# A new order table for the five engines of a fused decoder layer

### What does this kernel compute?

```python
Q = (x @ Wq + bq), K = (x @ Wk + bk), V = (x @ Wv + bv)      # 32 query heads, 8 key/value heads of 8
attn = softmax(Q K^T / sqrt(8)); x = layernorm(x + (attn V) @ Wo + bo)
# WKV scan over the 256 time steps, k = x, v = ctx, state (p, q, o)
no = max(o, u + kt); A = exp(o - no); E = exp(u + kt - no); y = (A*p + E*vt) / (A*q + E)
no2 = max(w + o, kt); A2 = exp(w + o - no2); E2 = exp(kt - no2); p, q, o = A2*p + E2*vt, A2*q + E2, no2
x = layernorm(x + y)
logits = x @ gate_w; rw = top_2(logits)
y = square(relu(x @ up_w)) @ down_w + (x @ expert_weight) * rw.sum()
x = layernorm(x + (layernorm(y) * gamma + beta))
```

### What was edited?

Every row of `AT` gets new ticks; the number of steps, their instructions, buffers and semaphores stay. The diff is cut to some rows, and rows of many ticks to their first line (in the first place of a row stands batch, chunk or group 0; in `load` the places are the loads `x_cols` 1, 2, 3, `x` 0, `ctx` 0, `post`, `up`, `x` 1, `ctx` 1, `down`, `x` 2, `ctx` 2, `x` 3, `ctx` 3).

```diff
@@ -47,169 +47,169 @@
-        "k": (1, 55, 127, 302),
...
-        "q0": (2, 77, 146, 362),
...
-        "q1": (10, 135, 192, 332),
...
-        "score_max": (30, 31, 40, 42, 47, 50, 52, 53, 64, 66, 74, 82, 84, 93, 96, 103, 105, 113, 122, 124, 129, 131,
-                      140, 141, 149, 153, 163, 166, 172, 181, 188, 196, 203, 207, 217, 225, 228, 237, 244, 250, 258,
...
-        "max": (32, 41, 44, 48, 49, 51, 63, 65, 70, 73, 76, 83, 85, 97, 98, 104, 114, 116, 123, 130, 138, 139, 142,
...
-        "load": (39, 54, 75, 80, 112, 156, 266, 267, 536, 579, 613, 641, 659, 660),
...
-        "kv": (-1, 68, 128, 303),
...
-        "m0": (71, 170, 276, 387, 533, 694, 852, 992),
...
-        "mt0": (72, 176, 277, 405, 534, 695, 853, 993),
...
-        "score_exp": (87, 89, 101, 102, 108, 110, 133, 136, 145, 150, 154, 165, 168, 174, 183, 186, 198, 201, 210,
-                      211, 221, 227, 235, 246, 254, 256, 265, 269, 281, 286, 295, 299, 306, 311, 320, 328, 340, 345,
...
-        "exp": (88, 100, 106, 107, 111, 132, 134, 147, 148, 158, 167, 173, 175, 184, 185, 187, 199, 202, 219, 223,
...
-        "v": (90, 248, 577, 908),
...
-        "pv0": (117, 229, 354, 469, 621, 782, 927, 1077),
...
-        "up0": (571, 723, 902, 940, 1146, 1186, 1258, 1305),
...
-        "down0_0": (654, -1, 1045, -1, 1205, -1, 1293, -1),
...
-        "nor3": (1059, 1081, 1219, 1267, 1301, 1331, 1338, 1350),
...
-        "store": (1060, 1147, 1225, 1320, 1337, 1339, 1340, 1351),
...
+        "k": (2, 38, 118, 302),
...
+        "q0": (3, 74, 141, 367),
...
+        "q1": (6, 129, 198, 323),
...
+        "score_max": (30, 32, 44, 45, 54, 58, 61, 63, 65, 69, 71, 77, 79, 85, 90, 94, 102, 106, 114, 116, 123, 126,
+                      134, 137, 149, 152, 163, 168, 174, 181, 191, 193, 204, 207, 219, 222, 233, 242, 251, 255, 262,
...
+        "max": (36, 40, 47, 53, 56, 60, 62, 64, 67, 72, 75, 80, 84, 89, 93, 98, 109, 111, 117, 120, 127, 132, 138,
...
+        "load": (1, 34, 76, 146, 153, 196, 221, 240, 382, 416, 420, 424, 450, 868),
...
+        "kv": (-1, 43, 124, 307),
...
+        "m0": (68, 165, 289, 394, 526, 699, 854, 995),
...
+        "mt0": (70, 171, 291, 398, 529, 702, 862, 997),
...
+        "score_exp": (82, 88, 92, 96, 101, 122, 125, 133, 136, 148, 151, 162, 169, 177, 180, 190, 192, 203, 206, 218,
+                      223, 232, 241, 250, 258, 261, 270, 275, 283, 286, 299, 305, 308, 318, 327, 330, 343, 348, 359,
...
+        "exp": (86, 91, 95, 100, 104, 128, 131, 139, 142, 155, 158, 166, 173, 179, 185, 194, 199, 210, 213, 226, 231,
...
+        "v": (87, 257, 573, 919),
...
+        "pv0": (108, 236, 353, 476, 609, 781, 929, 1083),
...
+        "up0": (576, 729, 904, 941, 1153, 1189, 1254, 1306),
...
+        "down0_0": (652, -1, 1044, -1, 1205, -1, 1289, -1),
...
+        "nor3": (1060, 1113, 1207, 1282, 1308, 1335, 1344, 1350),
...
+        "store": (1065, 1118, 1210, 1287, 1310, 1339, 1345, 1351),
...
```

More of the change, by code:

```diff
@@ L88, in decoder_layer @@
-        "load": (39, 54, 75, 80, 112, 156, 266, 267, 536, 579, 613, 641, 659, 660),
[L89 to L94, removed]
-        "kv": (-1, 68, 128, 303),
-        "m0": (71, 170, 276, 387, 533, 694, 852, 992),
-        "mt0": (72, 176, 277, 405, 534, 695, 853, 993),
-        "qs0": (-1, 78, 169, 379),
@@ L99, in decoder_layer @@
-        "mc0": (86, 197, 278, 429, 550, 701, 854, 1009),
-        "score_exp": (87, 89, 101, 102, 108, 110, 133, 136, 145, 150, 154, 165, 168, 174, 183, 186, 198, 201, 210,
[6 rows of a table removed]
-        "exp": (88, 100, 106, 107, 111, 132, 134, 147, 148, 158, 167, 173, 175, 184, 185, 187, 199, 202, 219, 223,
[19 rows of a table removed]
-        "start": (162,),
[7 rows of a table removed]
-        "att": (243, 426, 538, 588, 749, 938, 1064, 1187),
-        "att_e": (247, 427, 546, 600, 752, 955, 1065, 1197),
-        "xbo": (260, 280, 307, 624, 706, 929, 930, 1200),
[30 rows of a table removed]
-        "unit": (463, 643, 797, 881, 998, 1142, 1195, 1272),
@@ L169, in decoder_layer @@
-        "raw": (465, 640, 798, 880, 997, 1128, 1194, 1274),
[42 rows of a table removed]
-        "store": (1060, 1147, 1225, 1320, 1337, 1339, 1340, 1351),
+        "k": (2, 38, 118, 302),
+        "q0": (3, 74, 141, 367),
+        "k1": (4, 48, 161, 334),
+        "kr": (5, 52, 176, 354),
+        "vc": (7, -1, -1, -1),
+        "qh0": (9, 81, 157, 381),
+        "qr0": (12, 97, 202, 389),
+        "k2": (8, 57, 216, 361),
+        "k3": (10, 143, 370, 595),
+        "q1": (6, 129, 198, 323),
+        "qh1": (16, 140, 217, 341),
@@ new lines, in decoder_layer @@
+        "qr1": (20, 164, 224, 347),
+        "qc10": (21, 200, 259, 708),
+        "ksel": (11, 13, 15),
+        "qm0": (14, 105, 208, 397),
+        "ql0": (17, 110, 272, 401),
+        "qm1": (29, 183, 243, 358),
+        "ql1": (33, 187, 265, 366),
+        "qsel0": (19, 22, 23),
+        "qsel1": (24, 26, 28),
+        "kev": (18, 37),
+        "qsel2": (27, 35, 42),
+        "qev": (25, 31, 46, 55),
+        "score_max": (30, 32, 44, 45, 54, 58, 61, 63, 65, 69, 71, 77, 79, 85, 90, 94, 102, 106, 114, 116, 123, 126,
[6 rows of a table added]
@@ new lines, in decoder_layer @@
+        "max": (36, 40, 47, 53, 56, 60, 62, 64, 67, 72, 75, 80, 84, 89, 93, 98, 109, 111, 117, 120, 127, 132, 138,
[7 rows of a table added]
+        "load": (1, 34, 76, 146, 153, 196, 221, 240, 382, 416, 420, 424, 450, 868),
+        "clear_k": (-1, 59, 170, 249),
+        "clear_q": (-1, 83, 230, 315),
+        "clear_v": (-1, 147, 189, 197),
+        "qc12": (39, 215, 274, 444),
+        "qc11": (41, 188, 248, 719),
+        "parts0": (66, 159, 269, 385, 512, 688, 829, 986),
+        "kv": (-1, 43, 124, 307),
+        "m0": (68, 165, 289, 394, 526, 699, 854, 995),
@@ new lines, in decoder_layer @@
+        "mt0": (70, 171, 291, 398, 529, 702, 862, 997),
+        "qs0": (-1, 78, 150, 374),
+        "mc0": (73, 175, 294, 400, 531, 704, 865, 1000),
+        "score_exp": (82, 88, 92, 96, 101, 122, 125, 133, 136, 148, 151, 162, 169, 177, 180, 190, 192, 203, 206, 218,
[6 rows of a table added]
+        "exp": (86, 91, 95, 100, 104, 128, 131, 139, 142, 155, 158, 166, 173, 179, 185, 194, 199, 210, 213, 226, 231,
[19 rows of a table added]
+        "start": (245,),
[7 rows of a table added]
+        "att": (244, 407, 534, 597, 750, 946, 1061, 1194),
+        "att_e": (252, 411, 543, 601, 753, 950, 1064, 1197),
@@ L213, in decoder_layer @@
+        "xbo": (253, 280, 309, 629, 691, 913, 1013, 1206),
[30 rows of a table added]
+        "unit": (468, 638, 777, 874, 1029, 1137, 1193, 1275),
+        "raw": (478, 632, 790, 866, 1026, 1142, 1200, 1277),
[42 rows of a table added]
+        "store": (1065, 1118, 1210, 1287, 1310, 1339, 1345, 1351),
     }
```

### What does the profiler show before the change?

How to read it: one execution, slowest core, us unless ns; L and a number is a source line. 1 busy time by engine, 2 the same in 40 slices (tenths; PEclk the granted TensorE clock), 3 DMA queues, 4 the chain that set the end, 5 groups by cost and what they waited for, 6 DMA issues and landing times. The chain is left out here.

```text
span 206.1 us, 4390 instructions
## 1 busy us (share of the span) xinstructions
PE 191.7 (93%) x1300; PEld 112.7 (55%) x1300; DVE 171.7 (83%) x422; ACT 155.9 (76%) x344; POOL 119.3 (58%) x231
## 2 busy tenths in 40 slices
PE   7989899989998999999999999999999999998960
PEld 3734353443433325847486556664655687887950
DVE  7886787888989998999998999879977787877563
ACT  6650647968998889897999899998899993791620
POOL 8600747535786731695078824786749663485831
PEclk9995799999999999999999999999999999999997
DMA  4053164264223034340101000000010000000010
GB/s 128 13 180 93 44 144 172 64 188 145 57 68 95 19 94 132 142 163 0 38 0 49 2 6 10 2 3 6 8 51 3 0 0 27 3 27 0 27 51 25
DMA packets 13415, 11.76 MB, mean 57 GB/s; under 512 B 3664, under 2 KB 11344, under 8 KB 13136
## 3 DMA queue, kind: packets, MB, share of 16 engines
q1 hardware_dynamic: 13248, 11.35, 18.5%
q10 hardware_dynamic: 144, 0.13, 0.2%
HBM read 6.57 MB, written 1.05 MB: 37 GB/s over the span
## 5 line engine op out<-in xcount | busy, mean ns | idle before, releaser
L1280 DVE TENSOR_REDUCE maxima<-ps_max 128x2 f32<-128x512 f32 x128 | 83.0, 682 | 10.4 <-PE ps_max L663 10.2
L899 ACT ACTIVATE probs<-ps_exp 128x512 f32<-128x512 f32 x128 | 71.4, 595 | 9.9 <-PE ps_exp L676 8.9
L663 PE MATMUL ps_max<-k_rows,q_rows 64*128 64x256 bf16 x256 | 42.9, 278 | 3.6 <-DVE maxima L1280 3.1
L676 PE MATMUL ps_exp<-q_rows,k_rows 64*128 64x512 bf16 x128 | 40.0, 387 | 0.7 <-DMA q_rows<-max_t 0.7
L692 PE MATMUL ps_heads<-probs,v_cols 128*32 128x512 f32 x256 | 33.9, 604 | 0.0
L663 PEld LDWEIGHTS ps_max<-k_rows,q_rows 64*128 64x128 bf16 x256 | 14.8, 95 | 33.4 <-DVE maxima L1280 23.1
L1152 POOL TENSOR_TENSOR rstd<-var_eps,minus_half 128x1 f32<-128x1 f32 x32 | 19.1, 598 | 22.7 <-DVE var_eps L1245 22.6
L865 PE MATMUL ps_b<-down_sb,inner_t 128*128 128x256 f32 x112 | 27.1, 382 | 0.0
L848 PE MATMUL ps_b<-x_t,up_sb 128*128 128x128 f32 x192 | 25.2, 280 | 0.2 <-ACT relu_t L1034 0.2
L848 PEld LDWEIGHTS ps_b<-x_t,up_sb 128*128 128x128 f32 x192 | 22.9, 192 | 2.2 <-ACT relu_t L1034 1.3
L865 PEld LDWEIGHTS ps_b<-down_sb,inner_t 128*128 128x128 f32 x112 | 20.2, 190 | 2.7 <-ACT relu_t L1034 0.2
(11 more groups left out here) (151 smaller groups left out, 352.0 us busy)
## 6 DMA issues: line engine op xcount, KB each, us to landing
q_rows<-q_parts SPq DMA_DIRECT2D x42, 64.0 KB, 2.1
x_t<-in_x_cols SPq DMA_DIRECT2D x4, 256.0 KB, 3.1
x_in<-in_x SPq DMA_DIRECT2D x4, 256.0 KB, 4.4
ctx_t<-in_ctx_cols SPq DMA_DIRECT2D x4, 256.0 KB, 3.3
up_sb<-in_up_w SPq DMA_DIRECT2D x1, 1024.0 KB, 5.4
down_sb<-in_down_w SPq DMA_DIRECT2D x1, 1024.0 KB, 5.1
out_y<-y_out SPq DMA_DIRECT2D x8, 128.0 KB, 1.7
post_sb<-in_w_post SPq DMA_DIRECT2D x1, 906.0 KB, 5.8
```

What stands on the lines that cost most here:

```text
L663: last = nc.tensor.matmul(ps_max[n % 2][:, r, :], q_rows[b][at:at + HALF, g, REP * jj + 2 * half + r, h * P:h * P + P], k_rows[b][at:at + ...
L676: nc.tensor.matmul(ps_exp[n % 2][:, :], k_rows[b][at:at + HALF, JH * g + jj, kt * P:kt * P + P], q_rows[b][at:at + HALF, g, REP * jj:REP * ...
L899: nc.scalar.activation(probs[n % 8][:, :], ps_exp[n % 2][:, :], ACT.Exp, scale=SCALE).then_inc(s_exp, 1)
L1280: nc.vector.tensor_reduce(maxima[s % 2][:, g, j // JH, 0, at:at + 2], ps_max[n % 2][:, :, :], AX, ALU.max, negate=True).then_inc(s_max, 1)
```

### How fast was the old version?

| | us |
|---|---|
| time, median of 3 runs | 207.62 (207.61 to 209.5) |
| span of the profiled execution (its own time is not listed apart) | 206.1 |
| busy: TensorE matmul (PE) | 191.7 (93%) |
| busy: VectorE (DVE) | 171.7 (83%) |
| busy: ScalarE (ACT) | 155.9 (76%) |
| busy: GpSimd (POOL) | 119.3 (58%) |

### Faster or slower?

New time over old: 1.029, so slower.

| | before | after |
|---|---|---|
| time, median | 207.81 us | 214.77 us (211.62 to 215.58) |
| ratio | 1 | 1.029, 95% interval 1.018 to 1.039 |
| span of the profiled execution | 206.1 us | 213.4 us |
| PE busy | 191.7 us | 193.6 us |
| DVE busy | 171.7 us | 167.0 us |

Ratios and their intervals leave out executions that took over 1.5% longer than the fastest of the same kernel; medians and ranges hold them all. The kernel became slower by 2.9%, and no engine has more work: the busy times hardly moved, the span grew by 7.3 us.

The account below looks back on a forecast made before the run. In the first 30 us VectorE's maxima were taken to set the pace, if TensorE refills the score banks in time; 207.6 - 2.0 (idle time) - 0.7 (clock) gave about 205, predicted 205.0 us, range 200 to 211 us.

Parts of the forecast that it names:

- the time after the first 30 us: Later stretches such as 100 to 110 us: TensorE always busy, reordering has little to fill; tail order nearly the same; no term.
- The gain in the sum, 2.0 us and 0.7 us for the clock: First 30 us: 2.0 us from VectorE's idle time and 0.7 us for the clock, taken off 207.6 us.
- The clock: First 30 us, low granted clock (0.80 and 0.86): earlier work may lift it, up to 1 us more gain.
- The early idle time of VectorE: Behind batch 1's K and Q projections: most of 1.03 us and about half of 1.85 us go, so 2 us.
- The rival that was named, bursts of score units: Bursts of two and two let VectorE run dry; a dozen more 0.49 us bank waits, 212 us; slower by over 1%: 0.24.

### Why was the prediction wrong?

**The main cause, which the prediction did not have.** The new table changes the order of SyncE's transfers too. It issues the post weights (906 KB) at 37.8 us instead of 28.2, and the up weights (1 MB) 0.6 us ahead of the 32 KB of row maxima that the next exp units need, instead of 0.6 us behind them. The maxima then land 7.5 us after their issue, and TensorE stands still for 5.3 us (44.7 to 50.0 us), with VectorE and ScalarE behind it. With these two loads alone put back, and every other step in the new order, the kernel took 207.1 us, 1.001 times the kernel before (0.995 to 1.008), with no wait there; with the up load alone put in the new place in the old table, the kernel before took 215.4 us (2.4 us of which its trace had lost before that load went out). So the two loads account for the whole slowdown. How it divides between them is open: with the up load alone put back, four executions took 206.98 to 213.27 us, and no run put the post weights alone back.

**The step that failed: the time after the first 30 us was put at nothing.** The prediction said that later, "in a stretch such as 100 to 110 us", TensorE shows as busy all the time, so that reordering has little to fill, and its sum has no term for that time. That holds at most for what can be gained, not for what can be lost: from 44.7 to 50.0 us TensorE stood still for 5.3 us, and some 2 us more went at half clock behind it. Of the transfers the prediction named only batch 1's columns; it did not compare where the big weight loads stand against the small transfers that the engines wait for, and its way to a slower kernel ran through the score banks alone.

**The gain in the sum, 2.0 us and 0.7 us for the clock, did not come either.** With the two loads put back, the rest of the new order gives a ratio of 1.001, and its interval, 0.995 to 1.008, leaves no room for 2.7 us of 207.

**The clock.** It was forecast that work done earlier would raise the clock at 10 to 30 us and bring up to 1 us. The profile shows 0.93 and 0.56 there, against 0.80 and 0.86 before: less, not more. A second low stretch came with the wait in the new table: 0.82 in 48 to 50 and 0.50 in 50 to 52 us, after TensorE had done nothing since 44.7 us. The Trainium skill, "TensorE: Matmul & The Clock Gate", section "What's actually happening", says that the throttled level is the default and that activity releases it, which these rows bear out. The price can be read from the starts of the exponentials, counted in the timelines: the 25th starts 5.5 us later than with both loads put back (50.7 against 45.1 us), the 33rd 7.6 us later (60.4 against 52.8). So 5.5 us are the wait and a little around it, and about 2.1 us came in the eight units after it, in a stretch (50 to 60 us) with a mean granted clock of 0.69. The 7.6 us are about the difference of the medians, 214.8 - 207.1 = 7.7 us.

**The early idle time of VectorE: right in place and kind.** The 1.03 us before the ninth maximum went to nothing and the 1.85 us fell to 0.90; the ninth maximum started 1.0 us sooner (16.8 against 17.8 us). The sum of 2 us was too large, since 0.96 us of new idle time stands at 22.0 us, and the gain was given back at the low clock: the 25th maximum starts at 33.0 us against 31.8 before. With both loads put back it is 33.3 us, and the kernel still ends no slower, so that this loss is made up later: against the kernel before, the 49th exponential is still 1.6 us late (66.7 against 65.1), the 65th 0.3 us (81.3 against 81.1). Which step does it, no run isolates. Nor is this loss clearly the new table's: with the old order and the up load moved, which changes nothing before 44 us, the 25th maximum also started late, at 34.2 us, with a clock of 0.83 and 0.50 in the same two stretches. The length of this low stretch differed between runs, and why stays open.

**The rival that was named, bursts of score units: not the cause, though its 212 us lay nearer.** It asked for about a dozen more waits of VectorE for the score banks; there were 23 instead of 21, and the whole growth, from 10.2 to 16.4 us, is about the one wait of 5.4 us. With the same bursts and the two loads put back the kernel took 207.1 us.

### What carries over to other kernels?

When an order table changes, compare the DMA issues as one more engine: for each small transfer that a busy engine waits for, add up what was issued in the few microseconds before it. Here a load of 1 MB right behind such a transfer cost nothing that the time shows (207.1 us), the same load right ahead of it made the transfer take 5.4 us instead of 2.0, and giving the load to another engine's queue did not help (214.5 us). Count for such a wait also the stretch after it at half clock: here 5.3 us of wait became 7.6 us of time.

### What did the runs show of the hardware?

A transfer of 32 KB took 2.0 us from its issue to its use with no weights right ahead of it, 4.4 us behind 906 KB issued 4.5 us earlier, 5.4 us behind 1 MB issued 0.6 us earlier, and 7.5 us behind both; the delays nearly add (7.8 us). With the 1 MB on ScalarE's queue, issued 1.9 us ahead, it took 8.0 us, and a copy of 64 KB that stood before it in SyncE's queue took 8.4 us instead of 3.8.

A shorter wait did not spare the clock: with the up load alone put behind the maxima in the new table, TensorE stood still for 1.85 us (to 47.6 us) and was granted 0.50 from 48 to 52 us, as it was from 50 to 52 us behind the 5.3 us.

The first stretch of half clock was not the same from run to run of one order: the kernel before and its copy with the up load moved run the same steps until 44 us, and the granted clock from 20 to 30 us was 0.86 in the one and 0.50 in the other. In 19 further executions the kernel before took 204.8 to 211.1 us, with mean granted clocks between 0.956 and 0.996. A lead or a loss of 1 to 2 us in the first 35 us of one trace should therefore not be laid to the order of the work.
